# First feed-forward loop of an eight-core transformer kernel: VectorE's next block maxima placed ahead of the hidden product, both scalings in a row, masks 1 and 6 moved

## The edit

In iterations 2 and later VectorE does mask 0, both scalings, mask 1, the first two small steps of the norm bound, mask 2, one more, mask 3, the block maxima of the next unit, and then the hidden product. Mask 6 and the two small steps of the inverse (`prepare`, steps 2 and 3) come before `down_low`. In iteration 1 only the places of the maxima steps and of mask 6 change. No instruction is added or dropped.

```diff
@@ -1563,16 +1563,19 @@
                     norm1.stats(dve, range(QT))
                     for i in range(1, HT0 + 2):
                         new, old, older = i < HT0, i <= HT0, i >= 2
-                        small = itertools.chain(w12_in.bound(dve, 0) if i == 1 else (), w12_in.bound(dve, i) if new else (),
-                                                w12_in.prepare(dve, i + 1) if i + 1 < HT0 else ())
+                        bounds = itertools.chain(w12_in.bound(dve, 0) if i == 1 else (), w12_in.bound(dve, i) if new else ())
+                        maxima = iter(w12_in.prepare(dve, i + 1) if i + 1 < HT0 else ())
 
                         def mask(n):
                             if new:
                                 code.compare(dve, w12_in, i, n, over)
 
                         def some(n):
-                            for _ in itertools.islice(small, n):
+                            for _ in itertools.islice(bounds, n):
                                 pass
+
+                        def some_maxima():
+                            next(maxima, None)
 
                         mask(0)
                         if i == 1:
@@ -1580,37 +1583,41 @@
                             norm1.apply(dve, 1)
                         if old:
                             scaled12(i - 1)
-                        mask(1)
                         if i == 1:
+                            mask(1)
                             norm1.apply(dve, 2)
                             norm1.apply(dve, 3)
                         if old:
                             scaled3(i - 1)
-                        mask(2)
+                        if i >= 2:
+                            mask(1)
                         if i == 1:
+                            mask(2)
                             some(5)
                             norm1.low(dve, 0, NORM_T(0))
                             norm1.low(dve, 1, NORM_T(1))
                         some(2)
+                        if i >= 2:
+                            mask(2)
+                            some(1)
                         mask(3)
-                        some(1)
                         if i == 1:
+                            some(1)
                             norm1.low(dve, 2, NORM_T(2))
                             norm1.low(dve, 3, NORM_T(3))
+                        some_maxima()
                         if older:
                             product(i - 2)
                         some(1)
                         mask(4)
                         some(2)
                         mask(5)
-                        some(1)
+                        some_maxima()
+                        mask(6)
+                        some_maxima()
                         if old:
                             down_low(i - 1)
-                        mask(6)
-                        some(1)
-                        if old:
                             weights_low(i - 1, 0)
-                        some(1)
                         if older:
                             h_low(i - 2)
                         if i + 1 < HT0:
```

## The program it belongs to

```python
def nf4_quant_dequant(w):
    flat = w.reshape(-1, BLOCKSIZE)                      # BLOCKSIZE = 64
    absmax = jnp.max(jnp.abs(flat), axis=1, keepdims=True)
    normalized = flat / jnp.where(absmax == 0, 1.0, absmax)
    bounds = (NF4_CODE[:-1] + NF4_CODE[1:]) * 0.5
    idx = jnp.searchsorted(bounds, normalized)
    return (NF4_CODE[idx] * absmax).reshape(shape)
dq1 = nf4_quant_dequant(w1)    # w1, w2: 1376 x 512, w3: 512 x 1376
...
gate = jnp.einsum('bsd,hd->bsh', x, dq1)
up = jnp.einsum('bsd,hd->bsh', x, dq2)
h = jax.nn.silu(gate) * up
return jnp.einsum('bsh,dh->bsd', h, dq3)
```

## The kernel as it stood

| | before |
|---|---|
| median of 3 runs | 533.94 us (532.18 to 537.84) |
| profiled execution | 535.03 us, span of its slowest core 533.0 us |
| TensorE busy | 443.1 us (83%) |
| VectorE busy | 411.8 us (77%) |
| ScalarE busy | 279.7 us (52%) |
| GpSimd busy | 124.1 us (23%) |

### Profiler output for the unedited kernel

How to read it: one execution, slowest core, us unless ns; L and a number is a source line. 1 busy time by engine, 2 the same in 40 slices (tenths; PEclk the granted TensorE clock), 3 DMA queues, 4 the chain that set the end, 5 groups by cost and what they waited for, 6 DMA issues and landing times.

```text
span 533.0 us, 11316 instructions; the slowest of 8 cores (526.5 to 533.0 us)
## 1 busy us (share of the span) xinstructions
PE 443.1 (83%) x4672; PEld 224.3 (42%) x4672; DVE 411.8 (77%) x752; ACT 279.7 (52%) x360; POOL 124.1 (23%) x168
## 2 busy tenths in 40 slices
PE   3877778878768899999999999998376588989996
PEld 2433323333344444444444444446333355535453
DVE  5538888968799778988898885587699788488655
ACT  2433545654358867776787665344347576521111
POOL 4611222647320000000000000343638671000000
PEclk9988578978968989999999999999767887999999
DMA  8951000004101011101110011494400540000000
GB/s 219 299 128 62 31 2 3 2 3 61 30 0 41 3 41 41 42 2 41 42 42 2 2 62 60 125 262 149 168 16 20 171 160 2 1 1 1 1 21 20
DMA packets 28835, 31.71 MB, mean 59 GB/s; under 512 B 12528, under 2 KB 18288, under 8 KB 28528
## 3 DMA queue, kind: packets, MB, share of 16 engines
q1 hardware_dynamic: 27920, 30.39, 19.9%
q10 hardware_dynamic: 864, 0.59, 0.5%
HBM read 26.63 MB, written 0.52 MB: 51 GB/s over the span
## 4 chain that ended last, share of the span: by engine, by line
PE 45%; DVE 33%; issue 7%; DMA 4%; SPq 3%; ACT 3%; POOL 3%; ACTq 1%; DVEq 0%; POOLq 0%
PE turn L1689 12%; PE score L2229 7%; PE turn L989 5%; DVE nf_compared L1367 5%; DVE a_Mx L765 5%; PE score L1400 4%; PE score L959 2%; DVE nf_am L1273 2%; PE score L973 2%; PE score L2250 2%; DVE dq_unit L1975 2%; DMA a_Qst<-a_msp 2%; PE score L1405 2%; DMA select<-in_own_rows 2%; PE score L945 2%
## 5 line engine op out<-in xcount | busy, mean ns | idle before, releaser
L1377 ACT ACTIVATE nf_compared<-nf_vn,nf_offset 128x1536 f16<-128x1536 f32 x70 | 107.0, 1568 | 1.8 <-DVE ao L824 1.6
L699 ACT ACTIVATE a_PT<-score 128x1024 f32<-128x1024 f32 (+3 forms) x80 | 64.4, 810 | 64.3 <-PE score L973 45.0
L765 DVE TENSOR_REDUCE a_Mx<-score 128x2 f32<-128x256 f32 (+2 forms) x96 | 79.8, 860 | 22.1 <-PE score L945 21.5
L1400 PE MATMUL score<-nf_compared,nf_diag 64*64 64x512 f16 x800 | 73.7, 394 | 12.5 <-DVE nf_compared L1367 8.5
L1367 DVE TENSOR_SCALAR nf_compared<-nf_vn 128x1536 f16<-128x1536 f32 x80 | 76.0, 950 | 0.0
L973 PE MATMUL score<-a_Qst,a_Kst 50*128 50x256 f16 (+5 forms) x256 | 33.1, 303 | 30.9 <-DVE a_Mx L765 20.3
L1405 PE MATMUL score<-nf_compared,nf_diag 64*64 64x256 f16 x800 | 57.4, 274 | 0.0
L1962 POOL TENSOR_TENSOR nf_compared<-nf_compared,arena 128x256 f32<-128x256 f32 (+1 forms) x10 | 8.9, 921 | 191.4 <-DMA nf_compared<-in_w 191.4
L959 PE MATMUL score<-a_Kst,a_Qst 48*128 48x128 f16 (+2 forms) x192 | 35.4, 374 | 14.5 <-DMA a_Qst<-a_qs 9.7
L1400 PEld LDWEIGHTS score<-nf_compared,nf_diag 64*64 64x64 f16 x800 | 24.1, 108 | 49.4 <-issue 25.5
L611 POOL TENSOR_SCALAR_AFFINE_SELECT a_PT<-a_PT 128x256 f32<-128x256 f32 x64 | 30.1, 488 | 49.5 <-ACT a_PT L699 49.1
(11 more groups left out here) (255 smaller groups left out, 1024.4 us busy)
## 6 DMA issues: line engine op xcount, KB each, us to landing
nf_raw<-in_w SPq DMA_DIRECT2D x22, 256.0 KB, 3.8
dq_unit<-in_w SPq DMA_DIRECT2D x5, 1024.0 KB, 12.5
arena<-in_w SPq DMA_DIRECT2D x1, 2816.0 KB, 17.8
w_raw<-in_wqkv SPq DMA_DIRECT2D x4, 512.0 KB, 9.3
xres<-in_w SPq DMA_DIRECT2D x2, 1024.0 KB, 8.9
ao<-in_w SPq DMA_DIRECT2D x2, 1024.0 KB, 7.9
nf_vn<-in_wqkv SPq DMA_DIRECT2D x4, 384.0 KB, 4.8
nf_compared<-in_w SPq DMA_DIRECT2D x3, 512.0 KB, 6.2
```

The source lines that it names most:

```text
L699: act.activation(PT[hh][:, :, chunk_at[c]:chunk_at[c] + chunk_n[c]], score[pair_of["T", s, hh, c]][:, :, 0:chunk_n[c]], ACT.Exp, scale=sca ...
L765: dve.tensor_reduce(Mx[:, u, :, e, qt], score[pair_of["S", g, hh, t]][:, :, s_at[qt]:s_at[qt] + KEYS * (qt + 1)], AX.X, ALU.max).then_inc( ...
L1377: act.activation(signs[made % len(signs)], unit.vn[i % 2][:, :], ACT.Sign, scale=SIGN_LINES[n][0], bias=self.offset[:, n:n + 1]).then_inc( ...
L1400: prod = pe.matmul(bank[a][64 * j:64 * j + 64, :], self.diag[half, first + part, :], mask[half, j * D:(j + 1) * D], **ends)
```

## On the chip

The kernel now needs 2.3% less time.

The changed kernel takes 521.78 us, median of 4 runs (519.97 to 524.17), beside 534.61 us (532.18 to 537.84) for the kernel before: ratio 0.9767, 95% interval 0.9737 to 0.9797. It is 12.8 us faster. Executions in which the four cores of one die ran at a lower granted clock, and some per cent longer, are left out of every time and ratio here.

A forecast was written before the change was run, and what follows sets the result against it. It took TensorE and VectorE together to bound the loop from about 165 to 330 us; removing 0.62 and 0.57 us a unit, 9 x 1.2 = 10.8 us, gave 533.9 - 10.8 = 523.1 us; predicted 523.0, between 519.0 and 529.0.

The forecast's parts named there:

- The first wait: TensorE before the first sums: 0.57 us wait for the down scaling; with mask 1 moved, sums come about 0.6 us sooner.
- The maxima in VectorE's wait: VectorE before the hidden product: maxima, 1.21 us, just fit a wait shrinking from 1.94 to some 1.3 us.
- Mask 7: On VectorE after the hidden product: mask 7 comes 1.2 to 1.8 us sooner, ending TensorE's 0.62 us wait.
- what might keep half of the gain: In the loop: a new wait, for ScalarE's splits or mask 7, giving 528.5 us; no separate chance given.
- The term that was mis-sized: TensorE's idle per loop unit: 0.62 and 0.57 us taken off 17.48 us, leaving 16.3 us.
- The sum: Over the loop: nine full iterations at 1.2 us give 10.8 us, all reaching the end: 533.9 to 523.1 us.
- TensorE as what is left: In a loop unit after the change: TensorE is left as the bound, at 16.3 us.
- The rival: Whole loop at clock 0.89: TensorE's unit 18.3 us, time 541 us; slower by over 1% had chance 0.04.
- delays only what had slack: On VectorE: moving mask 6 ahead of the down split delays only work with slack; no gain or loss counted.

## Looking back

### Why the prediction was right, and what it had wrong

The main cause of the gain is that TensorE stood still twice in each unit of the loop, for VectorE's down scaling before the first sums and for VectorE's mask 7 near their end, and that the change takes the first wait away and nearly all of the second. A unit went from 17.48 to 16.12 us. Each part was shown by itself. With mask 1 put back between the scalings the unit is 16.76 us and the kernel's ratio to before 0.985. With the maxima put back behind the hidden product it is 16.81 us. In the kernel before, moving mask 1 alone gives 16.84 us and a ratio of 0.991. The scalings in a row are thus worth 0.64 us a unit, the early maxima 0.72 us (16.84 - 16.12), and the sum is the 1.36 us. The earlier mask 6 is worth nothing in a unit: with it put back the unit is the same 16.12 us. Its worth lies ahead of the first unit, in the clock, and is told below.

**The first wait.** The prediction read the gap before the first sums, which the profile calls "issue", as a wait for the down scaling, from the 0.10 us between the scaling's end and the sums' start, and said that the sums would come about 0.6 us sooner. Right: they came 0.64 us sooner, and the gap came back, with 0.11 us between the two, when mask 1 was put back. The Trainium skill's page "PSUM — Partial Sum Buffer", section "Engine vs sequencer instructions", says that VectorE's queue is strictly first in, first out and that matmuls keep program order. The traces agree: the down scaling waited for nothing but the 0.86 us of mask 1 ahead of it, and a late start of the sums held back the up product behind them.

**The maxima in VectorE's wait.** It said that the wait would shrink from 1.94 to some 1.3 us and that the maxima's 1.21 us would just fit. Right: with the scalings early and the maxima late the wait is 1.30 us, with both early 0.18 us.

**Mask 7.** It said that mask 7 would come 1.2 to 1.8 us sooner. Right: from one mask 7 to the next it is 1.36 us less, 0.64 us by the earlier up product and 0.72 us because mask 7 starts 7.66 us behind the hidden product's start instead of 8.38. The maxima had left 1.13 us (start to start) free there; 0.30 us of it went into a new wait of VectorE for ScalarE's high part of the gate, and the rest into small shifts of what lies between. Such a wait was named as what might keep half of the gain. It kept at most 0.07 us a unit: that much of TensorE's wait for mask 7 is left, start to start (0.18 us between two steps, where steps that wait for nothing are 0.11 us apart).

**The term that was mis-sized.** The sum took 0.62 + 0.57 = 1.19 us off a unit, the idle times that the profile shows before the two steps. It was 1.36 us. The profile counts idle from the modelled end of a matmul; with no wait the next one starts before that end. From start to start, the last gate matmul and the first sums lay 0.95 us apart (242.53 and 243.48) and then 0.31 us (249.31 and 249.62), which is 0.64 us and not 0.57. The step before mask 7 and mask 7's own lay 0.90 us apart (238.47 and 239.37) and then 0.18 us (245.97 and 246.15), which is 0.72 us and not 0.62. The nine iterations of the sum are right for the first wait; the second is gone in eight, as the last one has no next unit to take maxima of. So the loop gives 9 x 0.64 + 8 x 0.72 = 11.5 us, where 10.8 us was forecast.

**TensorE as what is left.** The prediction had TensorE as the bound after the change, at 16.3 us a unit. This step was wrong. In the first unit of the changed kernel TensorE had no down product to do, was busy for 14.66 us and stood still 1.43 us for a mask, and the unit took 16.12 us like the others. What takes 16.12 us is the ring of the two engines, with the same two parts in the first unit as later: 8.67 us from the hidden product to mask 7's step (237.48 to 246.15), in which VectorE has no wait but the 0.30 us for ScalarE, and 7.45 us from there through the gate, the first sums and the up product to the next hidden product (253.60), which is TensorE's work. VectorE's own list is close behind: with 0.87 us of TensorE's work left out of the gate the unit fell by 0.23 us only, to the 15.56 us that VectorE was busy and its 0.30 us of waiting, and TensorE waited for the scalings again.

**The clock.** The rival was a loop that runs at the 0.89 of full speed granted early in it. It didn't come: all eight cores of the changed kernel were granted 1.00, the 2.4 GHz level, from 160 to 300 us. Nor is 0.89 a level: it is the mean of a stretch of 15 us with a little over 3 us at 0.50, the 1.2 GHz level. The slowest core of the kernel before had two such falls (stretch, its length, busy time of PE, PEld, DVE, ACT and POOL, granted clock, DMA share, GB/s):

```profile
169.00:172.00 3.00, 3.00 (x8) 1.06 (x7) 3.00 (x4) 1.97 (x2) 0.00 (x0) 0.50 0.41 113
186.00:189.00 3.00, 2.94 (x20) 1.14 (x21) 3.00 (x5) 2.22 (x2) 0.00 (x0) 0.50 0.71 174
```

They lie at the two longest waits of TensorE in the loop, both for a mask of VectorE: 2.00 us until 167.54 us in iteration 1, and 2.15 us until 186.06 us in iteration 2. The change shortened both, to 1.03 and 1.43 us, and no core of it had a fall. With mask 6 alone put back behind the down split the first wait was 2.00 us again, and seven of eight cores fell there. So the prediction, which put mask 6 at nothing ("delays only what had slack"), was right for the unit and missed this. In the one profiled execution of each kernel the earlier mask 6 took the first fall away; the mean clocks of the other executions point the same way, but the intervals of the two ratios overlap.

**The sum.** From VectorE's last step of the input's low part, ahead of the loop, to the last hidden product it took 17.41 + 163.4 = 180.8 us before, on a core without a fall, and 16.73 + 152.5 = 169.2 us after: 11.6 us, where the terms give 11.5. The slowest core before lost 1.05 us to its first fall (18.46 us instead of 17.41) and 0.85 us to its second (a unit of 18.33 us beside 17.48), 1.9 us together. The measured 12.8 us lies between, with 1.3 us above the terms; how many falls the other executions had is not known, and the interval of the ratio (10.9 to 14.1 us) holds both. Behind the loop nothing was given back: from the last hidden product to the end it took 533.0 - 340.9 = 192.1 us before and 518.0 - 325.5 = 192.5 us after.

### What to carry to other kernels

Where two in-order engines feed each other in a loop, look for the waits of both in one unit: work of the one that nobody waits for goes into its wait, and what the other waits for goes ahead of it. Such moves add up as long as each takes out its own wait; here 0.64 and 0.72 us made 1.36 us. An engine that is busy for all of a unit need not be what sets its length: leave some of its work out and see how far the unit falls; here 0.87 us of it was worth 0.23 us. Price a wait of TensorE from start to start against a place where it doesn't wait, not by the idle time shown. The Trainium skill's page "Perfetto Trace Analysis", section "Optimization Strategy", advises to find the gaps of the engine that one is working for and what releases them; here the gap named "issue" was one of the two, and its releaser came from comparing ends and starts.

### What the runs showed of the hardware

In the profiled execution of the changed kernel eight cores with TensorE busy for all of a unit were granted 1.00 of the clock throughout the loop; the denser work cost no clock.

Early in the loop the granted clock fell to 0.50 for a little over 3 us on five cores of the kernel before, five of the kernel with mask 1 alone moved and seven of the one with mask 6 put back, and on none of the other four kernels. There were 24 falls between 160 and 200 us. Each began within 1.5 us of the end of a wait of TensorE of 2.00 or 2.16 us for a mask; 16 other waits of this length had no fall. Where mask 6 or the maxima come earlier, the waits in these places are 1.03 to 1.63 us; there are 72 of them in the traces, and none had a fall. What made the difference among the 40 long waits is not known. A fall cost 0.85 us in a unit of 17.48 us (slowest core), 1.46 us in one of 16.84 us, and 1.05 to 1.7 us ahead of the first hidden product.
